# Rows of B and C, and gates of two slots, laid side by side in DRAM and loaded in one transfer each, with their stores issued by ScalarE

### What is the reference?

```
x  = input;  xn = layernorm(x)
# state space branch, N = 16 states per channel
dt   = soft_clamp(softplus(xn @ Wdt.T + bdt), 0.001, 0.1)
B, C = xn @ WB.T, xn @ WC.T                    # 16 values each per token
dA   = exp(soft_clamp(dt * A)),  A = -exp(soft_clamp(A_log))
h_t  = dA_t * h_(t-1) + dt_t * B_t * x_t        # h: 128 channels x 16 states
h_t  = h_t * min(20 / |h_t|, 1)
y_t  = sum over states of h_t * C_t + Dp * x_t
# mixture of experts, 64 experts of width 64, 8 chosen per token by grouped top-k
routed = sum over e of combine[:, e] * (relu(xn @ up[e])**2 @ down[e])
shared = relu(xn @ sup)**2 @ sdown
out = x + y + routed + shared
```

### What was edited?

`bc_dram` becomes 8 blocks, one per chunk, of 16 states x (B row, C row) x 512 tokens, with 4 KB of padding behind each block; `gate_dram` becomes 8 blocks of 64 rows x 512 tokens, padded alike. So B and C of a state are 4 KB in one piece. The rows of the gates are reordered (first all first experts of the 32 slots, then all second ones), by writing `cc` through a permuted pattern, so the gates of two neighbouring slots are 4 KB in one piece too. `b_rows` and `c_rows` become two halves of one tile, loaded by one transfer under one semaphore after both of the earlier waits. The stores to DRAM move from SyncE to ScalarE, right behind the copies that make their data: two for B and C in slot 16, one for the gates in slot 27. SyncE keeps only the waits for their landing. `COPIES` and `GCOPIES` are 1, so the loops over `r` run once.

```diff
-    bc_dram = nc.dram_tensor("bc_dram", (2 * N, T), F32).ap()
-    gate_dram = nc.dram_tensor("gate_dram", (E, T), F32).ap()
-    gate_pairs = gate_dram.rearrange("(s h) t -> h s t", h=2)
+    COPIES = 1
+    GCOPIES = 1 if COPIES == 1 else 2
+    PAD = 1024
+    bc_dram = nc.dram_tensor("bc_dram", (NCH, COPIES, N * 2 * CT + PAD), F32).ap()
+    gate_dram = nc.dram_tensor("gate_dram", (NCH, GCOPIES, E * CT + PAD), F32).ap()
+    def bc_rows_of(c):
+        return bc_dram[c][:, 0:N * 2 * CT].rearrange("r (n w t) -> r n w t", n=N, w=2)
+    def gate_rows_of(c):
+        return gate_dram[c][:, 0:E * CT].rearrange("r (e t) -> r e t", e=E)
...
-        b_rows, c_rows = sb("b_rows", [P, BUFS, CT]), sb("c_rows", [P, BUFS, CT])
+        bc_rows = sb("bc_rows", [P, BUFS, 2, CT])
+        b_rows, c_rows = bc_rows[:, :, 0, :], bc_rows[:, :, 1, :]
...
             def rows(c, n, first):
                 j = n % BUFS
                 if n == 0:
-                    sp.wait_ge(bc_ready, c + 1)
-                    alone(sp)
-                    sp.dma_start(bc_dram[:, sl(c)], bc_all[:, sl(c)]).then_inc(bc_stored, 16)
-                    sp.wait_ge(bc_stored, 16 * (c + 1))
+                    sp.wait_ge(bc_stored, 32 * (c + 1))
                     alone(sp)
                 if not first or n >= BUFS:
                     sp.wait_ge(scan_done, c * N + n - BUFS + 1)
-                alone(sp)
-                sp.dma_start(b_rows[:, j, :], bc_dram[n:n + 1, sl(c)].broadcast_to([P, CT])).then_inc(b_loaded[j], 16)
                 if n == BUFS:
                     sp.wait_ge(ym_done, c * N + 1)
                 elif not first or n > BUFS:
                     sp.wait_ge(yacc_done, c * (N - 1) + n - BUFS + (1 if n < BUFS else 0))
                 alone(sp)
-                sp.dma_start(c_rows[:, j, :], bc_dram[N + n:N + n + 1, sl(c)].broadcast_to([P, CT])).then_inc(c_loaded[j], 16)
-            def gates_out(c):
-                sp.wait_ge(gate_ready, c + 1)
-                alone(sp)
-                sp.dma_start(gate_dram[:, sl(c)], gate[:, :]).then_inc(gate_stored, 16)
-                sp.wait_ge(gate_stored, 16 * (c + 1))
-                alone(sp)
+                for r in range(COPIES):
+                    part = slice(r * P // COPIES, (r + 1) * P // COPIES)
+                    sp.dma_start(bc_rows[part, j, :, :], bc_rows_of(c)[r:r + 1, n].broadcast_to([P // COPIES, 2, CT])
+                                 ).then_inc(b_loaded[j], 16)
             def gates_in(c, i):
...
+                if i == 0:
+                    sp.wait_ge(gate_stored, 16 * (c + 1))
+                    alone(sp)
                 wait(sp, gated_done, 2 * (k - SBUFS + 1))
                 for half in range(2):
-                    sp.dma_start(gate_rows[half * I:(half + 1) * I, j, :, :],
-                                 gate_pairs[half:half + 1, 2 * i:2 * i + 2, sl(c)].broadcast_to([I, 2, CT])
+                    for r in range(GCOPIES):
+                        part = slice(half * I + r * I // GCOPIES, half * I + (r + 1) * I // GCOPIES)
+                        row = half * PAIRS + 2 * i
+                        sp.dma_start(gate_rows[part, j, :, :],
+                                     gate_rows_of(c)[r:r + 1, row:row + 2].broadcast_to([I // GCOPIES, 2, CT])
+                                     ).then_inc(g_loaded[j], 16)
...
                     a.activation(bc_all[:, sl(pc)], M[0:2 * N, :], ACT.Copy).then_inc(bc_ready, 1)
+                    act_e.wait_ge(bc_ready, pc + 1)
+                    alone(act_e)
+                    for w in range(2):
+                        act_e.dma_start(bc_rows_of(pc)[:, :, w, :].rearrange("r n t -> n r t"),
+                                        bc_all[w * N:(w + 1) * N, sl(pc)].unsqueeze(1).broadcast_to([N, COPIES, CT])
+                                        ).then_inc(bc_stored, 16)
...
                     a.activation(gate[:, :], M[0:E, :], ACT.Copy).then_inc(gate_ready, 1)
+                    act_e.wait_ge(gate_ready, pc + 1)
+                    alone(act_e)
+                    act_e.dma_start(gate_rows_of(pc).rearrange("r e t -> e r t"),
+                                    gate[:, :].unsqueeze(1).broadcast_to([E, GCOPIES, CT])).then_inc(gate_stored, 16)
...
-                    ch.then(v.tensor_tensor(cc[:, :, :], picked[:, :, :], root[:, :, :], ALU.mult))
+                    ch.then(v.tensor_tensor(cc[:, :, :].rearrange("p k (h s) -> p k s h", h=2),
+                                            picked[:, :, :].rearrange("p k (s h) -> p k s h", h=2),
+                                            root[:, :, :].rearrange("p k (s h) -> p k s h", h=2), ALU.mult))
...
-                dve.wait_ge(c_loaded[n % BUFS], 16 * (c * (N // BUFS) + n // BUFS + 1))
+                dve.wait_ge(b_loaded[n % BUFS], 16 * COPIES * (c * (N // BUFS) + n // BUFS + 1))
```

More of the change, by code:

```diff
@@ L207, in layer_program @@
         b_loaded = [sem(f"b_loaded{j}") for j in range(BUFS)]
-        c_loaded = [sem(f"c_loaded{j}") for j in range(BUFS)]
         ot_ready, ot_done, res_ready, gmax_done = (
@@ L342, in gates_in @@
                 j = k % SBUFS
+                if i == 0:
+                    sp.wait_ge(gate_stored, 16 * (c + 1))
+                    alone(sp)
                 wait(sp, gated_done, 2 * (k - SBUFS + 1))
                 for half in range(2):
-                    sp.dma_start(gate_rows[half * I:(half + 1) * I, j, :, :],
-                                 gate_pairs[half:half + 1, 2 * i:2 * i + 2, sl(c)].broadcast_to([I, 2, CT])
-                                 ).then_inc(g_loaded[j], 16)
+                    for r in range(GCOPIES):
[4 more added lines that the diff above has]
+                                     ).then_inc(g_loaded[j], 16)
             def transfers(c, first, last):
@@ L357, in transfers @@
                     if n == 1:
-                        gates_out(c)
                         gates_in(c, 0)
@@ L806, in mul @@
                 if slot % 2 == 0:
-                    dve.wait_ge(g_loaded[k // 2 % SBUFS], 32 * (k // 2 // SBUFS + 1))
+                    dve.wait_ge(g_loaded[k // 2 % SBUFS], 32 * GCOPIES * (k // 2 // SBUFS + 1))
                 dve.wait_ge(up_done, c * SLOTS + slot + 1)
@@ L852, in chunk @@
                         b = b_rows[:, n % BUFS, :]
-                        dve.wait_ge(b_loaded[n % BUFS], 16 * (c * (N // BUFS) + n // BUFS + 1))
+                        dve.wait_ge(b_loaded[n % BUFS], 16 * COPIES * (c * (N // BUFS) + n // BUFS + 1))
                         v.tensor_tensor(b, dtx_all[:, sl(c)], b, ALU.mult).then_inc(db_done, 1)
```

### Where does the old version spend its time?

How to read it: one execution, slowest core, us unless ns; L and a number is a source line. 1 busy time by engine, 2 the same in 40 slices (tenths; PEclk the granted TensorE clock), 3 DMA queues, 4 the chain that set the end, 5 groups by cost and what they waited for, 6 DMA issues and landing times.

```text
span 799.3 us, 8104 instructions
## 1 busy us (share of the span) xinstructions
PE 596.2 (75%) x1690; PEld 294.4 (37%) x1690; DVE 604.5 (76%) x1179; ACT 485.9 (61%) x939; POOL 298.8 (37%) x218
## 2 busy tenths in 40 slices
PE   3167778877697876867777867887769777696886
PEld 1133334433353433433333433433334333343443
DVE  4556697857977699766996769776797669965785
ACT  4544756648574776647665575755857477564564
POOL 2334244324444333432343324523444433342333
PEclk9979899988999989997999989999899999997999
DMA  9588976799768996789867997699976999678992
GB/s 213 107 163 169 222 206 152 169 167 266 191 140 171 214 242 178 157 165 231 225 169 145 171 264 199 149 174 170 256 207 148 152 218 244 174 138 169 259 262 59
DMA packets 102321, 149.34 MB, mean 187 GB/s; under 512 B 17952, under 2 KB 34944, under 8 KB 102272
## 3 DMA queue, kind: packets, MB, share of 16 engines
q1 hardware_dynamic: 101552, 148.66, 82.9%
q10 hardware_dynamic: 720, 0.17, 0.1%
HBM read 143.03 MB, written 5.77 MB: 186 GB/s over the span
## 4 chain that ended last, share of the span: by engine, by line
DMA 41%; DVE 18%; issue 14%; SPq 11%; ACT 9%; PE 6%; POOL 1%; DVEq 0%; POOLq 0%; ACTq 0%
DMA gate_rows<-gate_dram 32%; SPq L345 7%; DMA gate_dram<-gate 6%; DVE relu L810 5%; DMA bc_dram<-bc_all 2%; DVE c_rows L820 2%; PE DN L1003 2%; SPq L331 2%; SPq L325 1%; DVE masked L703 1%; ACT L553 1%; PE U L954 1%; DVE t2c L739 1%; POOL yacc L468 1%; ACT hsq L602 1%
## 5 line engine op out<-in xcount | busy, mean ns | idle before, releaser
L468 POOL TENSOR_TENSOR yacc<-yacc,c_rows 128x512 f32<-128x512 f32 x120 | 197.2, 1644 | 381.8 <-DVE c_rows L820 381.8
L616 ACT ACTIVATE act<-relu 128x512 f32<-128x512 f32 x256 | 160.9, 628 | 270.3 <-DVE relu L810 260.9
L1003 PE MATMUL DN<-act,down 128*128 128x512 f32 x512 | 282.4, 635 | 0.0
L810 DVE SCALAR_TENSOR_TENSOR relu<-U,gate_rows 128x512 f32<-128x512 f32 x256 | 173.7, 678 | 135.3 <-DMA gate_rows<-gate_dram 131.5
L954 PE MATMUL U<-x_hi,up_hi 128*128 128x512 f32 x256 | 144.2, 563 | 131.3 <-DVE relu L810 130.7
L954 PEld LDWEIGHTS U<-x_hi,up_hi 128*128 128x128 f32 x256 | 51.5, 201 | 247.8 <-DVE relu L810 224.8
L862 DVE TENSOR_TENSOR_SCAN DC<-DC,carry,b_rows 128x512 f32<-128x512 f32 x96 | 122.9, 1280 | 23.3 <-ACT DC L593 18.1
L1003 PEld LDWEIGHTS DN<-act,down 128*128 128x128 f32 x512 | 103.7, 203 | 25.5 <-issue 0.2
L955 PE MATMUL U<-x_lo,up_hi 128*128 128x512 f32 x256 | 108.5, 424 | 0.0
L956 PE MATMUL U<-x_hi,up_lo 128*128 128x512 f32 x256 | 107.7, 421 | 0.0
L854 DVE TENSOR_TENSOR b_rows<-dtx_all,b_rows 128x512 f32<-128x512 f32 x128 | 96.1, 751 | 0.0
(11 more groups left out here) (124 smaller groups left out, 533.0 us busy)
## 6 DMA issues: line engine op xcount, KB each, us to landing
gate_rows<-gate_dram SPq DMA_DIRECT2D x256, 256.0 KB, 9.2
b_rows<-bc_dram SPq DMA_DIRECT2D x128, 256.0 KB, 8.9
c_rows<-bc_dram SPq DMA_DIRECT2D x128, 256.0 KB, 8.9
xs<-in_L_attn_x SPq DMA_DIRECT2D x8, 256.0 KB, 5.8
down<-in_L_ffn_down_w SPq DMA_DIRECT2D x4, 512.0 KB, 7.3
xr<-in_L_attn_x SPq DMA_DIRECT2D x8, 256.0 KB, 6.0
rest_kept_dram<-rest SPq DMA_DIRECT2D x8, 256.0 KB, 8.6
out<-res SPq DMA_DIRECT2D x8, 256.0 KB, 7.4
```

Source lines behind the costliest of these rows:

```text
L468: g.tensor_tensor(yacc[:, :], yacc[:, :], c_rows[:, n % BUFS, :], ALU.add).then_inc(yacc_done, 1)
L616: a.activation(act_at(slot), relu[:, slot % 2, :], ACT.Square).then_inc(sq_done, 1)
L810: v.scalar_tensor_tensor(out=relu[:, slot % 2, :], in0=U[slot % 2][:, :], scalar=0.0, in1=gate_rows[:, k // 2 % SBUFS, slot % 2, :], op0=A ...
L1003: mm(DN[:, par(c)], w, act_at(slot), start=slot == 0, stop=slot == SLOTS - 1).then_inc(down_done, 1)
```

### How fast was the old version?

| what | value |
|---|---|
| median of 3 runs | 801.61 us (797.53 to 803.5) |
| the profiled execution's own time | 801.14 us |
| its span | 799.3 us |
| mean granted TensorE clock | 0.93 |
| DMA moved | 149.34 MB, 187 GB/s on average |

### What happened to the run time?

The edit saved 10.8% of the run time.

The changed kernel takes 714.05 us as the median of 4 runs (712.04 to 720.68), the kernel before beside it 802.56 us; the ratio is 0.892 with a 95% interval of 0.885 to 0.899. The profiled execution took 712.04 us with a span of 710.1 us.

A forecast was written before the change was run, and what follows sets the result against it. Transfers were taken to bound each chunk's first half, VectorE the second. Start 44.8, seven full chunks (593) and a last of 73.5 gave 711.3 us of span; plus 1.8 made 713, rounded to 714; range 686 to 774.

The forecast's parts named there:

- A full chunk, 84.7 us: Each of seven full chunks: 74.7 VectorE work + 4.6 ScalarE wait + 2.0 TensorE wait + 2.5 + 0.9, against 95.1.
- my ends: Permuted write of cc: taken as 0, with -0.7 to +1.2 us per chunk as its limits.
- 2.5 and 0.9: Per full chunk: 2.5 us VectorE idle time left in the first half, 0.9 us exposed cost of ScalarE's store issues.
- The last chunk, 73.5 us: Last chunk: 61.4 work, 5 us tail waits, 2 at its head, 5 for its higher transfer demand; 73.5 against 89.0.
- The start, 44.8: Time counted for the kernel's start, taken as unchanged at 44.8 us.
- ScalarE's issues: Three store issues per chunk, 0.45 us each unhindered, 1.7 with a full queue; 1.35 taken, two thirds exposed: 0.9 us.
- The gates' store: At the handover: gates leave at 505.56 plus 0.45, land at about 511.5; first gates issued 4 us earlier.
- The condition "from 235 GB/s on": First multiplication to slot 14: seven states, 7.3 MB, in about 31 us; from 235 GB/s transfers no longer bound it.
- The reason for the rate: First halves: rows 16 KB apart may share memory, limiting to 165 GB/s; consecutive 4 KB pieces cover more, giving 245 or more.
- The split of the gain: Stores on ScalarE bring the first multiplication 4.0 us earlier per handover; faster row transfers shorten the first halves.
- rival B: Transfer rates stay; only the handover helps, 4 us seven times, ScalarE's issues hidden: 772 us; chance 0.18.
- Rival D: All rows become slow, the second half losing its 245 GB/s: 907 us at 165, about 840 at 180; chance 0.05.

The follow-up runs named there:

- the swap of halves: Kernel before, each load reading the other half's rows (state n those of (n + 8) mod 16, gate pairs likewise): 786.08 us, one execution.
- the compact variant: Kernel before with stores on ScalarE and padded DRAM blocks per chunk, rows in old order, 2 KB pieces, separate B and C transfers: 715.82 us, ratio 0.891.

### Why was the prediction right?

The forecast was 714 us, and the median 714.05. The mechanism was right in its main step: transfers bind the first half, the second half shows a faster rate for the same transfers, and once the rows lie elsewhere TensorE and VectorE bind the first half. That the two numbers agree to 0.1 us is luck: the terms were off by more than that in both directions, the reason given for the rate was wrong, and the last step from 713 to 714 was rounding.

- **A full chunk, 84.7 us**: the mean of the seven is 84.7, of 80.8 for the first and about 85.3 for the others. The wait for TensorE at the handover, put at 2.0, is 2.04 in the one shown. VectorE's work, taken over unchanged as 74.7, has a mean of 75.2; of the 0.5 us more, 0.18 are the permuted write of `cc` (1.15 to 1.33 us, inside my ends); the wait for ScalarE is 5.0 in place of 4.6. That is 0.9 us too little, and the rest came to about 2.4 us where I had 2.5 and 0.9.
- **The last chunk, 73.5 us**: measured 74.2. **The start, 44.8**: 43.2; I had left it unchanged. Of the 1.6 us, 1.1 are the first gates, for which VectorE waits 6.9 us in place of 8.0.
- **ScalarE's issues**: two take 0.78 us and one 0.46, near the unhindered price, and the decay behind the pair starts after 0.93 us of idle time. VectorE's next instructions don't wait for it. With the layout fixed, kernels with and without these issues both have chunks of 85.3 us from the third on, so the 0.9 us that I added per chunk is not to be seen.

```profile
421.28 0.78 ACTq L575 DMA_DIRECT2D bc_dram<-bc_all  x2
422.11 0.58 ACT L607 ACTIVATE DC<-DC 128x512 f32<-128x512 f32 x1 [0.93 <-ACT bc_all L571]
```

- **The gates' store** takes 2.4 us from issue to landing on the page of after, where I had carried over 5.8 with its wait. The first gates are issued 7.2 us earlier, not 4, and it doesn't matter, since TensorE sets the first multiplication either way.
- **The condition "from 235 GB/s on"** was too strict. First halves of the middle chunks run at 214 to 231 GB/s; in the fifth chunk the DMA engines are full at 214, which is 6.8 MB in 31.9 us, and VectorE doesn't wait for gates. I had let 7.3 MB, seven states, land within the stage; the buffers filled during the handover seem to carry the rest.
- **The reason for the rate** ("pieces of 4 KB that follow each other cover more") fails as written. 2 KB pieces in compact blocks gain all of it; so do 4 KB pieces 32 KB apart. What I had read rightly was that the two stages differ in nothing but addresses, which the swap of halves shows directly. The claim beside it, that rows 16 KB apart get in each other's way, can't hold as it was put, for the second halves have the same pitch; only gate rows 0 to 31 were slow, and probably only together with B and C. The Trainium skill's rule on the row pitch (DMA: Bandwidth & Descriptors, "Latency and other measured facts") proved a good hint at a pitch below those it lists: adding 4 KB to a pitch of 16 KB takes first halves from 173 to 180 GB/s to 210 to 252. Whether it is the same mechanism no run here shows, and a pitch of 32 KB with 4 KB pieces was not slow. Its line-rate rule ("Specifications") is in accord with the compact variant, where piece size changes nothing; I had used it for the rival in which nothing is gained, and that didn't follow.
- **The split of the gain** was wrong in size. I gave the stores 4 us per handover in any case, 28 us. With the old placement they bring 34 us (rival B's sum for that case, 772, was measured at 768), with the new one 3.6 us, within the scatter.

Rival D had its foundation: place alone can make rows slow. None of the seven other placements tried did so throughout.

### What carries over to other kernels?

When full DMA engines move the same transfers at two different rates, look at which rows of DRAM are read together before resizing or merging transfers; changing the pitch of a tensor is a one-line test, and here it brought 65 of 88 us for one tensor and 78 for both. Gains from a better transfer rate and from an earlier start of the queue didn't add up here: each covers what the other saves. A forecast that hits its number may still have its reason wrong; here only the variant with 2 KB pieces showed it. And once the transfers are out of the way, read ScalarE's list at the longest wait that is left; work for the next chunk that stands ahead of what another engine waits for may be able to go one place back, as it could here.

### What did the runs show of the hardware that was not expected?

- Broadcast reads of 2 KB rows ran at 163 to 177 GB/s (DMA shares of 0.80 to 0.92) or at 248 to 276 GB/s (0.96 to 1.04) by the rows' place alone (the swap of halves). The slow rate came with gate rows 0 to 31 at a pitch of 16 KB; a pitch of 20 KB for the gates or for B and C took first halves to 221 to 260 GB/s.
- Pieces of 4 KB were no faster than pieces of 2 KB at good places: in the middle chunks, first halves of 214 to 231 and of 216 to 225 GB/s, and 85.3 and 85.2 us for a chunk.
- Compact blocks are not all alike: the changed kernel's six middle chunks need DMA shares of 0.74 to 0.94 for the same work, and in the fifth one's first half the engines are full (1.03) at 214 GB/s, where the first chunk's have 1.03 at 261. Why is open.
